# First cross-attention: its keys moved into the attention's own block, buffers and banks

**Trace summary.** One profiled execution on the slowest core, in us unless ns is written; L12 is line 12 of the kernel. 1 busy time (PEld: TensorE's weight loads), 2 busy tenths in 40 slices (PEclk: granted clock), 3 DMA queues, 4 the chain that ended last, 5 costly groups with the idle time before them and its releaser, 6 DMA issues. The chain is left out here.

```text
span 2934.1 us, 46483 instructions
## 1 busy us (share of the span) xinstructions
PE 2539.3 (87%) x16232; PEld 1599.6 (55%) x16370; DVE 1869.2 (64%) x3935; ACT 1487.4 (51%) x2688; POOL 427.1 (15%) x639
## 2 busy tenths in 40 slices
PE   3999999999997567676777689789989989999998
PEld 1777777777774233333333355455556755556555
DVE  5577777777776789999999812366657742222222
ACT  1555555555653578888888711166656631111110
POOL 1112121121210122222222100011113310000000
PEclk9999999999999678888888789999999989999999
DMA  4000000000001599999999910300000001111110
GB/s 186 1 1 0 0 0 0 0 0 0 0 0 36 98 215 197 193 202 194 198 196 195 200 44 1 120 18 1 1 3 14 12 27 56 41 55 40 58 41 31
DMA packets 579045, 196.25 MB, mean 67 GB/s; under 512 B 537860, under 2 KB 565760, under 8 KB 577856
## 3 DMA queue, kind: packets, MB, share of 16 engines
q1 hardware_dynamic: 574312, 186.30, 32.4%
q10 hardware_dynamic: 4568, 7.74, 0.7%
HBM read 57.54 MB, written 2.23 MB: 20 GB/s over the span
## 5 line engine op out<-in xcount | busy, mean ns | idle before, releaser
L1577 DVE TENSOR_SCALAR_CACHE_REDUCE x_row<-x_p_s,x_nsq 128x1024 f32<-128x1024 f32 x512 | 623.0, 1274 | 16.4 <-PE x_p_s L1395 16.4
L1457 ACT ACTIVATE x_ints<-x_row,x_nb 128x2048 uint16<-128x2048 f32 x256 | 511.6, 1999 | 114.4 <-DMA x_turned<-x_ints 72.7
L1395 PE MATMUL x_p_s<-x_kT,x_qz 128*128 128x512 bf16 x937 | 346.1, 457 | 163.9 <-DVE x_row L1577 151.8
L2524 DVE TENSOR_TENSOR f_h<-f_act_g,f_p_u 128x512 f32<-128x512 f32 (+1 forms) x132 | 90.7, 687 | 505.6 <-PE f_p_y L2426 485.6
L2469 ACT ACTIVATE f_act_g<-f_p_g 128x512 f32<-128x512 f32 (+1 forms) x132 | 78.8, 597 | 550.2 <-PE f_p_g L2414 550.2
L2414 PE MATMUL f_p_g<-f_xT,f_wg 128*128 128x512 f32 x528 | 252.2, 600 | 1.2 <-ACT f_xT L2453 1.2
L2426 PE MATMUL f_p_y<-f_wd,f_h 128*128 128x256 f32 (+1 forms) x1056 | 249.0, 379 | 0.0
L2414 PE MATMUL f_p_u<-f_xT,f_wu 128*128 128x512 f32 x528 | 248.5, 593 | 0.0
L2426 PEld LDWEIGHTS f_p_y<-f_wd,f_h 128*128 128x128 f32 (+1 forms) x1056 | 200.5, 190 | 82.3 <-issue 61.3
L1395 PEld LDWEIGHTS x_p_s<-x_kT,x_qz 128*128 128x128 bf16 x1024 | 72.7, 104 | 313.8 <-DVE x_row L1577 292.0
L1408 PEld LDWEIGHTS x_p_o<-x_vi,x_turned 128*128 128x128 f16 x4096 | 143.2, 100 | 150.7 <-DMA x_turned<-x_ints 89.3
(11 more groups left out here) (329 smaller groups left out, 4573.5 us busy)
## 6 DMA issues: line engine op xcount, KB each, us to landing
f_share<-f_kept SPq DMA_DIRECT2D x32, 256.0 KB, 3.1
x_turned<-x_ints SPq DMA_TRANSPOSE x256, 4.8
f_share<-f_kept SPq DMA_DIRECT2D x16, 224.0 KB, 3.0
f_share<-f_kept SPq DMA_DIRECT2D x16, 192.0 KB, 2.7
f_wg<-in_L_ffn_w_dram SPq DMA_DIRECT2D x2, 1408.0 KB, 7.8
f_wu<-in_L_ffn_w_dram SPq DMA_DIRECT2D x2, 1408.0 KB, 8.7
f_wd<-in_L_ffn_w_dram SPq DMA_DIRECT2D x1, 2816.0 KB, 13.1
f_share<-f_kept SPq DMA_DIRECT2D x16, 160.0 KB, 2.5
```

The source lines that it names most:

```text
L1395: mm = pe.matmul(p_s[n % SLOTS][:, c * BANK:(c + 1) * BANK], qz[b % 2][:, par, a, :], kT[:, a, at:at + BANK], start=True, stop=True)
L1457: act.activation(ints[k][:, :], rows[k][:, :, :].rearrange("p s n -> p (s n)"), ACT.Exp, bias=nb[:, k:k + 1], scale=-1.0, accum_out=esum[: ...
L1577: dve.tensor_scalar(rows[k][:, half, :], p_s[n % SLOTS][:, :], nsq[:, b % 2, h:h + 1], HIGHEST, ALU.mult, ALU.min, accum_out=(low if half ...
```

**Starting point.**

| | before |
|---|---|
| three timed runs, us | 2935.20, 2936.66, 2939.29 (median 2936.66) |
| profiled execution, own time, us | 2936.43 |
| its span, us | 2934.1 |
| TensorE (PE) busy, share of the span | 2539.3, 87% |
| VectorE (DVE) busy | 1869.2, 64% |
| ScalarE (ACT) busy | 1487.4, 51% |
| mean granted TensorE clock | 0.934 |

**Reference program.**

```python
kv = (cond @ Wkv + bkv).reshape(1, -1, 2, H, hd)
k, v = (kv[:, :, 0], kv[:, :, 1])
...
q = _fq_sym(q, axis=-1)      # s = max|q| / 127 over the head's 16 numbers
k = _fq_sym(k, axis=-1)
v = _fq_sym(v, axis=2)       # s = max|v| / 127 over all 2,048 keys
attn = jnp.einsum('bhqd,bhkd->bhqk', q, k)
attn = jax.nn.softmax(attn.astype(jnp.float32), axis=-1)
attn = _fq_unsigned(attn, axis=-1)
out = jnp.einsum('bhqk,bhkd->bhqd', attn, v)
...
return out @ Wp + bp
```

**Modification.** The block of `x0_keys` is dropped. A class `ContextKeys` emits its work inside the block of `x0_attend`, in SBUF buffers (`rows`, `ints`) and PSUM banks (`p_s`, `p_o`) which the attention has anyway. The first query tile is projected and turned between pairs of context tiles. The third bf16 part of a key is written by the subtraction itself, without the copy; the parts go to two buffers in turn. The second half of the search for the biggest value is done after the first unit, the scales are made after the second and stored after the third; the reciprocal is taken of the short column and spread with the scales.

```diff
         half = B // 2
         vraw = [home[:, :, :].rearrange("p t n -> p (t n)").rearrange("p (b h) -> p b h", b=half) for home in (ahead.wg, ahead.wu)]
-        x0_keys(core, kT, svu, rsv, vraw)
         x0_attend(core, kT, svu, rsv, vraw, ahead)
 
 
-def x0_keys(core, kT, svu, rsv, vraw):
...
+class ContextKeys:
+    TWOS = B // 2
+    def __init__(self, core, sem, kT, vraw, rows, columns, p_s, p_in, p_v):
+        self.core, self.kT, self.vraw = core, kT, vraw
+        flat = [r[:, :, :].rearrange("p s n -> p (s n)") for r in rows]
+        self.wkv = flat[0][:, 0:4 * H].rearrange("p (t n) -> p t n", t=KT)
+        self.cb = flat[0][:, 4 * H:6 * H].rearrange("p (j h) -> p j h", j=2)
+        self.inT = flat[0][:, 6 * H:8 * H].rearrange("p (t n) -> p t n", n=P)
+        self.kq, self.kqn, self.kval = (flat[1][:, 2 * i * H:2 * (i + 1) * H] for i in range(3))
+        self.amax, self.scl, self.rec = (flat[1][:, 6 * H + 2 * i * XH:6 * H + 2 * (i + 1) * XH] for i in range(3))
+        self.cmax = flat[2][:, 0:2 * H].rearrange("p (j h) -> p j h", j=2)
+        self.stat, self.scales = (flat[2][:, 2 * H + i * 3 * KT:2 * H + (i + 1) * 3 * KT] for i in range(2))
+        self.krep = [rows[3][:, i, :].bitcast(BF16).rearrange("p (h c d) -> p h c d", c=4, d=XD) for i in range(2)]
+        self.columns = columns[:, :].bitcast(F32)[:, 0:2 * KT * P].rearrange("p (t n) -> p t n", n=P)
+        self.p_kv, self.p_kT, self.p_in, self.p_v = p_s[0], p_s[1][:, :].bitcast(BF16), p_in, p_v
...
+    def sync_start(self, sp):
+        self.pair(sp, 0)
+        sp.dma_start(self.wkv, self.core.A["L0_xattn_Wkv"].rearrange("(t p) n -> p t n", p=P)).then_inc(self.loaded, 16)
+    def sync(self, sp):
+        for i in range(1, self.TWOS):
+            sp.wait_ge(self.turned, i)
+            self.pair(sp, i)
+        sp.wait_ge(self.ctx_in, 32 * self.TWOS)
+        sp.wait_ge(self.loaded, 16)
+    def tensor(self, pe, between):
...
+        for i in range(self.TWOS + 2):
+            if 0 <= i - 1 < self.TWOS:
+                project(i - 1)
+            if i < self.TWOS:
+                turn_in(i)
+            if i >= 2:
+                turn_reps(i - 2)
+            for piece in between.get(i, ()):
+                piece(0)
+        pe.wait_ge(self.rep_read, self.TWOS)
+        pe.wait_ge(self.k_read, self.TWOS)
+        pe.wait_ge(self.v_read, self.TWOS)
...
+    def spread_scales(self, pe):
+        pe.wait_ge(self.v_steps, 5)
+        for t in range(2 * KT):
+            mm = pe.matmul(self.p_v[:, t * P:(t + 1) * P], self.columns[:, t, :], self.core.ident[:, :], start=True, stop=True)
+        mm.then_inc(self.v_turn, 1)
...
+        for i in range(TWOS + 2):
+            if 0 <= i - 1 < TWOS:
+                projected(i - 1)
+            if i < TWOS:
+                inputs_up(i)
+            if i >= 2:
+                reps_up(i - 2)
+            for piece in between.get(i, ()):
+                piece(0)
+    def vector(self, dve, between):
+        ch = Chain(dve, self.steps, 8)
+        kq3, kqn3, kv3 = (t.rearrange("p (h d) -> p h d", d=XD) for t in (self.kq, self.kqn, self.kval))
+        for i in range(2):
+            dve.memset(self.krep[i][:, :, 3, :], 0.0).then_inc(self.zeroed, 1)
+        dve.wait_ge(self.zeroed, 2)
+        for i in range(self.TWOS):
+            krep = self.krep[i % 2]
+            ch.start(i)
+            dve.wait_ge(self.k_read, i + 1)
+            ch.link(dve.tensor_reduce(self.amax, kq3, AX.X, ALU.max, apply_absolute_value=True))
+            ch.link(dve.tensor_scalar(self.scl, self.amax, 1.0 / QMAX, FLOOR, ALU.mult, ALU.max))
+            ch.link(dve.reciprocal(self.rec, self.scl))
+            dve.tensor_tensor(kqn3, kq3, bcast(self.rec, [P, 2 * XH, XD]), ALU.mult).then_inc(self.kq_used, 1)
+            dve.wait_ge(self.kq_used, i + 1)
+            ch.link(dve.tensor_scalar(self.kqn, self.kqn, ROUND, ROUND, ALU.add, ALU.subtract))
+            ch.link(dve.tensor_tensor(kv3, kqn3, bcast(self.scl, [P, 2 * XH, XD]), ALU.mult))
+            after(dve, self.rep_made, i - 1)
+            ch.link(dve.tensor_copy(krep[:, :, 0, :], kv3))
+            ch.link(dve.tensor_tensor(kv3, kv3, krep[:, :, 0, :], ALU.subtract))
+            ch.link(dve.tensor_copy(krep[:, :, 1, :], kv3))
+            ch.end()
+            dve.tensor_tensor(krep[:, :, 2, :], kv3, krep[:, :, 1, :], ALU.subtract).then_inc(self.reps, 1)
+            dve.wait_ge(self.reps, i + 1)
+            if i == self.TWOS // 2 - 1:
+                self.biggest_value(dve, 0)
+            for piece in between.get(i, ()):
+                piece(0)
+    def biggest_value(self, dve, j):
+        dve.wait_ge(self.v_read, self.TWOS // 2 * (j + 1))
+        dve.tensor_reduce(self.cmax[:, j, :], self.vraw[j].rearrange("p b h -> p h b"), AX.X, ALU.max,
+                          apply_absolute_value=True).then_inc(self.biggest, 1)
+    def value_scales(self, dve):
+        stat, scales = self.stat, self.scales
+        dve.wait_ge(self.v_turn, 1)
+        dve.tensor_reduce(stat[:, 0:2 * KT], self.p_v[:, :].rearrange("p (t n) -> p t n", n=P), AX.X, ALU.max).then_inc(self.v_steps, 1)
+        dve.wait_ge(self.v_steps, 1)
+        dve.tensor_tensor(stat[:, 2 * KT:3 * KT], stat[:, 0:KT], stat[:, KT:2 * KT], ALU.max).then_inc(self.v_steps, 1)
+        dve.wait_ge(self.v_steps, 2)
+        dve.tensor_scalar(scales[:, 0:KT], stat[:, 2 * KT:3 * KT], 1.0 / QMAX, FLOOR, ALU.mult, ALU.max).then_inc(self.v_steps, 1)
+        dve.wait_ge(self.v_steps, 3)
+        dve.reciprocal(scales[:, KT:2 * KT], scales[:, 0:KT]).then_inc(self.v_steps, 1)
+        dve.wait_ge(self.v_steps, 4)
+        dve.tensor_copy(self.columns, bcast(scales[:, 0:2 * KT], [P, 2 * KT, P])).then_inc(self.v_steps, 1)
+        dve.wait_ge(self.v_steps, 5)
+    def scales_up(self, dve, svu, rsv):
+        dve.wait_ge(self.v_turn, 2)
+        dve.tensor_scalar(svu[:, :], self.p_v[:, 0:H], UNIT, None, ALU.mult).then_inc(self.v_steps, 1)
+        dve.tensor_copy(rsv[:, :], self.p_v[:, H:2 * H]).then_inc(self.v_steps, 1)
+        dve.wait_ge(self.v_steps, 7)
...
-                for j in range(2):
-                    ch.link(dve.tensor_copy(krep[:, :, j, :], kv3))
-                    ch.link(dve.tensor_tensor(kv3, kv3, krep[:, :, j, :], ALU.subtract))
-                dve.tensor_copy(krep[:, :, 2, :], kv3).then_inc(reps.sem, 1)
...
+        keys = ContextKeys(core, sem, kT, vraw, rows, ints[3], p_s, p_s[2][:, 0:BANK], p_o)
         block = ctx.enter_context(nc.Block())
 
         def jobs(u, at):
@@ -1325,7 +1332,9 @@
 
         @block.sync
         def _(sp):
+            keys.sync_start(sp)
             sp.dma_start(wq[:, :, :], A["L0_xattn_Wq"].rearrange("(t p) n -> p t n", p=P)).then_inc(wq_in, 16)
+            keys.sync(sp)
             sp.dma_start(wp[:, :, :], A["L0_xattn_Wp"].rearrange("(t p) n -> p t n", p=P)).then_inc(wp_in, 16)
             for u in range(UNITS):
                 k = u % ROWS_KEPT
@@ -1410,11 +1419,14 @@
                 mm.then_inc(o_made, 1)
 
             turn_x(0)
-            project_q(0)
-            turn_reps(0)
+            keys.tensor(pe, {1: [project_q], 6: [turn_reps]})
             for u in range(UNITS + PER_TILE):
                 if u < UNITS:
                     scores(u)
+                if u == 1:
+                    keys.turn_biggest(pe)
+                if u == 2:
+                    keys.spread_scales(pe)
                 if 0 <= u - LATE < UNITS:
                     values(u - LATE)
                 jobs(u, {1: [(turn_x, 1)], 3: [(project_q, 1)], 8: [(turn_reps, 1)], 11: [(turn_o, -1)], 13: [(project_o, -1)]})
@@ -1458,9 +1470,7 @@
                                accum_out=esum[:, b, h:h + 1]).then_inc(e_up, 1)
 
             x_turned_up(0)
-            query_up(0)
-            reps_up(0)(0)
-            reps_up(1)(0)
+            keys.scalar(act, {1: [query_up], 7: [reps_up(0), reps_up(1)]})
             for u in range(UNITS + PER_TILE):
                 jobs(u, {0: [(x_turned_up, 1)]})
                 if u < UNITS:
@@ -1585,8 +1595,7 @@
                     dve.wait_ge(v_scaled, j + 1)
                     dve.tensor_scalar(vi[:, j * whole:(j + 1) * whole, :], vraw[j], ROUND, ROUND, ALU.add, ALU.subtract).then_inc(v_up, 1)
 
-            for piece in (largest, scale, inverse):
-                piece(0)
+            keys.vector(dve, {0: [largest], 1: [scale], 2: [inverse]})
             for u in range(UNITS + PER_TILE):
                 if u < UNITS:
                     pass_over(u, 0)
@@ -1594,6 +1603,12 @@
                 if u < UNITS:
                     pass_over(u, 1)
                 jobs(u, {3: [(largest, 1)], 4: [(inverse, 1), (divided, -1)], 12: [(residual, -1)], 13: [(moments, -1)]})
+                if not u:
+                    keys.biggest_value(dve, 1)
+                if u == 1:
+                    keys.value_scales(dve)
+                if u == 2:
+                    keys.scales_up(dve, svu, rsv)
                 if u == ROWS_KEPT - 1:
```

(106 more changed lines are left out.)

**Predicted.** VectorE was taken to set the pace where the change acts. 19.2 us removed less 6.4 given back is 12.8; with 1.5 gained in the loop, 14.3 us saved: 2922 us, 8 times in 10 between 2915 and 2930.

**After the run.** New time over old: 0.9957, so close to no change.

The kernel takes 2926.39 us in the median of six runs (2920.08 to 2930.65), against 2937.97 us in six runs of the kernel before (2935.20 to 2942.17). The ratio is 0.9957, with a 95% interval of 0.9943 to 0.9971: 12.6 us faster (2937.97 x 0.0043), between 8.5 and 16.7 us.

What follows compares the result with a forecast made beforehand.

Steps and rivals of the forecast that it cites:

- VectorE sets the pace in the units: In the 256 units VectorE's score passes are busy 623.0 us, idle ahead 16.4 us; VectorE work added there costs full length.
- The first pass waits only for the last key parts: From the biggest-value search to the first score pass, 24.0 us become some 4.8 us; 19.2 us go away.
- 6.4 us are given back in the first three units: Added to VectorE there: search 3.64 us, one reduction 0.69 us, and a spread, two copies and such, estimated 2.1 us.
- The key loop gains 1.5 us: Loop over context pairs: copies save 3.4 us; query steps add about 1 us on VectorE, its projection lengthens TensorE and ScalarE.
- The danger that was named: Stages behind the attention: two points less TensorE clock over the last 1,250 us would cost 25 us, ending at 2947 us.

**Why the prediction was right, and what it missed.**

2922 us were predicted, between 2915 and 2930; 2926.39 us were measured. In microseconds saved, 14.3 were forecast from the sum and 12.6 measured (8.5 to 16.7), and the traces show 12.1 in the changed stretch (105.49 us before, 93.36 after, from the first context load to the fifth unit). Faster was given 0.90.

The main cause of the gain is that the first query's serial chain over four engines (TensorE, ScalarE, VectorE, GpSimd), which stood between the keys and the first score pass, now runs between the context tiles. With the keys, the scales and the first query in one block but one after the other, the stretch took 100.48 us; with the query alone moved between the tiles it took 92.05 us, 8.4 us less. With the scales left in the first units, putting the query back behind the keys cost 5.9 us (93.24 to 99.12 us; the kernel 2934.59 us in place of 2927.66), and 7.7 us if the start is left out, which was 1.8 us quicker in that trace with the same instructions. In the traces the whole gain splits, from one kernel to the next, into 3.1 us for the shorter key loop (two blocks and everything in series, with the new code of the keys: 102.35 us against 105.49), 1.9 us for the shared block, 8.4 us for the query between the tiles, and 1.2 us lost by the scales in the first units: 12.2 us. The totals bear out the 8.4 us (7.9 us by the ratios) and the sum of the first two parts (5.0 us in the traces, 1.2 to 7.3 us by the ratio). How that sum divides is not confirmed: the kernel with two blocks should have been 3.1 us faster than the kernel before and was, by its ratio, between 1.5 us faster and 5.0 us slower.

Step by step:

- **VectorE sets the pace in the units, so time saved ahead of them counts in full.** Right. The passes stayed at 623.6 us, and from the fifth unit's first pass to the last unit's last the kernel took 680.2 us before and 680.6 after (997.87 to 1678.05, 986.83 to 1667.43).
- **The first pass waits only for the last key parts, 4.8 us, which takes 19.2 us away.** Right: 5.13 us, so 18.9 us.
- **6.4 us are given back in the first three units.** Right: 6.08 us. But that the scales are better off there than ahead of the first pass, as the change has them, is not so. VectorE idles 5.13 us ahead of the first pass, and the search of 3.64 us fits into that. With the scales made there the stretch was 1.2 us shorter, by one trace; the totals can't show it.
- **The key loop gains 1.5 us: 3.4 us for the copy, less what the query costs.** Near: 1.95 us. With two blocks and everything in series the loop took 50.13 us, 3.3 us under the 53.45 before. In the pair of kernels that differ in the query alone it costs the loop 0.9 us (50.53 and 51.44), where the sum had counted 1.9 us for it (3.4 less 1.5).
- **The start was taken as unchanged; it was no term of the sum.** This is the term that was missed. From the first context load to the first key it took 14.01 us in place of 11.33, 2.7 us lost, which is more than the whole difference between 14.3 and 12.1 us; the small errors of the other terms (0.3 us too much taken away, 0.3 us too much given back, 0.45 us too little in the loop) make up the rest.

The start, in two timelines; first the kernel before, all engines:

```profile
892.38 0.81 SPq L1133 DMA_DIRECT2D x_cb<-in_ctx_dram  x2
...
893.23 0.43 SPq L1135 DMA_DIRECT2D x_wkv<-in_L_xattn_Wkv_dram  x1
...
897.75 3.37 PE L1162 MATMUL x_p_kv<-x_wkv,x_inT 128*128 128x512 f32 x4 [1.10 <-DMA x_wkv<-in_L_xattn_Wkv_dram]
...
901.17 1.88 PE L1162 MATMUL x_p_kv<-x_wkv,x_inT 128*128 128x512 f32 x4
...
903.71 0.69 DVE L1230 TENSOR_REDUCE x_amax<-x_kq 128x32 f32<-128x512 f32 x1 [10.51 <-ACT x_kq L1200]
```

And the kernel after:

```profile
893.47 0.81 SPq L1108 DMA_DIRECT2D x_row<-in_ctx_dram  x2
...
894.33 0.43 SPq L1112 DMA_DIRECT2D x_row<-in_L_xattn_Wkv_dram  x1
894.80 0.47 SPq L1336 DMA_DIRECT2D x_wq<-in_L_xattn_Wq_dram  x1
...
900.29 3.62 PE L1142 MATMUL x_p_s<-x_row 128*128 128x512 f32 x4 [2.24 <-DMA x_row<-in_L_xattn_Wkv_dram]
...
904.13 2.60 PE L1142 MATMUL x_p_s<-x_row 128*128 128x512 f32 x4
...
907.48 0.69 DVE L1224 TENSOR_REDUCE x_row<-x_row 128x32 f32<-128x512 f32 x1 [13.33 <-ACT x_row L1192]
```

The first projection began at 900.29, 6.8 us after the first context load's issue, against 5.4 us before: the key weights (issued at 894.33) took 5.5 us to land, against 4.1. Behind them the query weights' load is now in flight (894.80). With that load issued later, the key weights took 4.1 us again and the first key came 2.1 us earlier, so this load is the cause of their late landing. The Trainium skill, "DMA: Bandwidth & Descriptors", section "Issuing engines are not separate DMA queues", says of DMAs that they "ultimately run on the same 16 DMA engines and interleave with each other", and the traces agree with it: the key weights took 4.8 to 5.6 us in the five traces with the other load behind them, and 4.1 to 4.2 us in the three without. The rest, 1.2 us, is TensorE's clock. Four matmuls of 128x512 f32 take 1.88 us before at the second half of the projection (901.17) and 2.60 us after (904.13), still partly at the lower of the two levels; at that level four took 3.62 us (900.29). Ahead of the projection TensorE had waited 2.24 us for the weights, against 1.10 us before. The Trainium skill, "TensorE: Matmul & The Clock Gate", Part 1, describes these two levels, 1.2 and 2.4 GHz, with the rate released by activity; here the ratio of 3.62 to 1.88 us, 1.93, fits the two levels. This part of the loss is not fixed to the load: with the query behind the keys the load was there, yet the second half took 1.88 us and the first key came after 12.12 us, so that the start lost 0.8 us and not 2.7.

The danger that was named, a lower clock in the stages bound by TensorE, did not come: from 1,700 to 2,900 us the granted clock was 0.98 in both profiles.

**What to carry to other kernels.**

Look for a serial chain over several engines at the head of a stage that one engine paces, and run it between the steps of the stage before: here it took 9.6 us off the way to the first pass for 0.9 us more in the loop that took it in. Work for the pacing engine costs its full length inside the paced stage, and little in a wait that is already there: the scales cost 6.07 us in the units and 4.85 us ahead of them, where their longest step, 3.64 us, ran in a wait of 5.1 us. And a load that is issued early for something later runs beside the load that is needed first: send it behind the first use. Here that brought the first key 2.1 us earlier, and 0.9 us over the stretch.

**What the runs showed of the hardware that was not expected.**

Two instructions, one on GpSimd and one on VectorE, were slower side by side than apart. Timeline of the changed kernel, run again, where GpSimd makes the three copies of the query while VectorE multiplies keys:

```profile
925.82 1.10 POOL L1503 TENSOR_SCALAR x_qn<-x_qn 128x256 f32<-128x256 f32 x1
...
926.21 0.69 DVE L1227 TENSOR_TENSOR x_row<-x_row 128x512 f32<-128x512 f32 x1
...
927.00 1.05 POOL L1508 CAST x_qrep<-x_qn 128x768 bf16<-128x768 f32 x1
...
927.40 1.19 DVE L1230 TENSOR_TENSOR x_row<-x_row 128x512 f32<-128x512 f32 x1
...
929.08 0.69 DVE L1233 TENSOR_TENSOR x_row<-x_row 128x512 f32<-128x512 f32 x1
```

The multiplication of two SBUF tensors took 1.19 us at 927.40, where the same form took 0.69 us at all other places of the key loop (at 926.21 and 929.08, for example), and GpSimd's cast took 1.05 us in place of the 0.82 us that it took with the query behind the keys. GpSimd's TENSOR_SCALAR (925.82) beside the multiplication at 926.21 slowed nothing, so not every pair meets. The slow multiplication came in every kernel with the query between the context tiles and in none of the others. The Trainium skill, "GPSIMD Engine Reference", section 1, Specifications, names contention with VectorE instructions "with two SBUF inputs"; the trace agrees for the cast, at a price of 0.50 us on VectorE for one meeting, and not for the TENSOR_SCALAR, beside which the same multiplication with two SBUF inputs kept its 0.69 us.

TensorE's clock moved small differences about. With the query weights loaded later, the first key came 2.1 us earlier, and the loop took 1.15 us longer. TensorE's timeline behind VectorE's search, where it had idled 3.85 and 3.84 us, in the changed kernel run again and then with the query weights loaded later:

```profile
940.24 1.89 PE L1149 MATMUL x_p_s<-identb,x_row 128*128 128x128 bf16 x16 [3.85 <-DVE x_row L1236]
...
943.17 1.88 PE L1142 MATMUL x_p_s<-x_row 128*128 128x512 f32 x4 [0.19 <-issue]
```

```profile
940.48 1.89 PE L1151 MATMUL x_p_s<-identb,x_row 128*128 128x128 bf16 x16 [3.84 <-DVE x_row L1238]
...
943.44 3.01 PE L1144 MATMUL x_p_s<-x_row 128*128 128x512 f32 x4 [0.22 <-issue]
```

The same instructions meet the two levels of the clock differently: the first four matmuls of the next projection took 1.88 us in one kernel and 3.01 us in the other, and the granted clock from 940 to 950 us was 0.84 and 0.71. VectorE's wait for that pair, 1.92 us, became 3.08 us. So more than half of the 2.1 us saved ahead of this loop was lost again by the moment at which the clock rose. That an earlier start brings this about is not shown. With the first query behind the keys, where the first key came 12.12 us after the first context load, the four matmuls took 3.62 us and the wait was 3.02 us; with two blocks and everything in series the first key came as early (11.78 us), yet they took 2.15 us and the wait was only 1.36 us:

```profile
937.34 2.15 PE L1142 MATMUL x_p_s<-x_row 128*128 128x512 f32 x4
```

A difference of about 1 us between two traces of this stretch can be the clock's alone.
